# Step orders of two pipelined local transformers, a gelu wait order, and the last chunk of each layer normalisation

## The edit

In the two local transformers the lists of steps of all five engines are in a new order, and so are the rings of banks that go with them; the sync engine's reload of W1 and W2 is taken one iteration later in its list. Some steps move over the boundary of an iteration, with a lag that is one less. The wait of gelu for the up product stands ahead of its wait for the down product. In `normalise`, which runs ahead of seven sublayers, the inverse roots are spread to chunks 0 and 3 first, then to 1 and 2; ScalarE copies those of chunk 3 from PSUM to SBUF, and GpSimd multiplies chunk 3 by them, while VectorE multiplies chunks 0 to 2.

```diff
--- before.py
+++ after.py
@@ -181,6 +181,7 @@
 
 SEED = float(0x5F3759DF)
 ROOT_STEPS = 8
+SPREAD_PAIRS = ((0, 3), (1, 2))
 SMALL = 0.1875
 SMALL_SEED = 1577244204.0
 HALF = P // 2
@@ -262,8 +263,8 @@
         p_bc = m.ps("p_bc", [P, NC, BANK])
         p_var, p_rootT, p_idle = p_bc[:, NC - 1, 0:P], p_bc[:, NC - 2, 0:P], p_bc[:, 0, :]
         p_weights = p_bc[:, 1, :]
-        cleared, centred, squared, summed, kept, roots, turned, copied, spread = (
-            net.sem(f"{tag}_ln_{n}") for n in ("cleared", "centred", "squared", "summed", "kept", "roots", "turned", "copied", "spread"))
+        cleared, centred, squared, summed, kept, roots, turned, copied, spread, moved = (
+            net.sem(f"{tag}_ln_{n}") for n in ("cleared", "centred", "squared", "summed", "kept", "roots", "turned", "copied", "spread", "moved"))
         x = net.xT[:, :, :].rearrange("p b l -> p (b l)")
         z = net.zT[:, :, :].rearrange("p b l -> p (b l)")
         part = lambda t, q: t[:, q * BANK:(q + 1) * BANK]
@@ -284,6 +285,9 @@
             if late_pool:
                 pool.wait_ge(roots, 1 + ROOT_STEPS)
                 late_pool(pool)
+            pool.wait_ge(moved, 1)
+            pool.wait_ge(kept, NC)
+            nc.gpsimd.tensor_tensor(part(z, NC - 1), part(z, NC - 1), part(sq, NC - 1), ALU.mult)
 
         @block.tensor
         def _(pe):
@@ -312,7 +316,7 @@
             pe.wait_ge(copied, 1)
             if weights:
                 pe.wait_ge(weights.ready, 1)
-            for pair in ((0, 1), (2, 3)):
+            for pair in SPREAD_PAIRS:
                 for j in range(NT):
                     for q in pair:
                         rows = slice(GAP * q, GAP * (q + 1))
@@ -335,6 +339,8 @@
             nc.scalar.activation(rootT[:, :], p_rootT, ACT.Copy).then_inc(copied, 1)
             for q in range(NC // 2, NC):
                 keep(q)
+            act.wait_ge(spread, 1)
+            nc.scalar.activation(part(sq, NC - 1), p_bc[:, NC - 1, :], ACT.Copy).then_inc(moved, 1)
 
         @block.vector
         def _(dve):
@@ -345,9 +351,9 @@
             dve.wait_ge(cleared, 1)
             dve.wait_ge(roots, 1)
             inverse_root(nc, dve, roots, 1, var[:, :, :], seed[:, :, :], by_tile(root[:, :]), [t[:, :, :] for t in tmp])
-            for q in range(NC):
+            for q in range(NC - 1):
                 dve.wait_ge(kept, q + 1)
-                dve.wait_ge(spread, q // 2 + 1)
+                dve.wait_ge(spread, 1 if q == 0 else 2)
                 nc.vector.tensor_tensor(part(z, q), part(z, q), p_bc[:, q, :], ALU.mult)
     net.release_past()
 
@@ -861,9 +867,9 @@
 
 
 PAIRS_OF_BANKS = [("qk", 4, 1), ("probs", 5, 1), ("score", 4, 0), ("qk", 4, 2), ("probs", 5, 2), ("qk", 4, 3),
-         ("probs", 5, 3), ("probs", 4, 0), ("score", 4, 1), ("score", 4, 2), ("score", 4, 3), ("qk", 3, 0)]
-PROJECTIONS = [("rotated", 3, 1), ("rotated", 3, 2), ("v_ready", 4, 1), ("rotated", 3, 3), ("rotated", 3, 4), ("rotated", 3, 5),
-         ("rotated", 3, 6), ("rotated", 3, 7), ("v_ready", 4, 2), ("v_ready", 4, 3), ("v_ready", 3, 0), ("rotated", 2, 0)]
+         ("probs", 5, 3), ("probs", 4, 0), ("qk", 3, 0), ("score", 4, 1), ("score", 4, 2), ("score", 4, 3)]
+PROJECTIONS = [("rotated", 3, 3), ("v_ready", 4, 2), ("v_ready", 4, 3), ("rotated", 3, 4), ("rotated", 3, 5), ("rotated", 3, 6),
+         ("rotated", 3, 7), ("rotated", 2, 0), ("v_ready", 3, 0), ("v_ready", 3, 1), ("rotated", 2, 1), ("rotated", 2, 2)]
 QK_COUPLES = QK_UNITS // 2
 
 FREED = {"score": "exped", "probs": "probs_copied", "qk": "qk_copied"}
@@ -1099,10 +1105,10 @@
 
             def iteration(run):
                 run(move_v, 0, 0)
+                run(next_w1, 2, 0)
+                run(next_w2, 2, 0)
                 run(next_wo, 1, 0)
-                run(next_w1, 1, 0)
                 run(next_wqkv, -1, 0)
-                run(next_w2, 1, 0)
 
             load_rest(sp)
             sp.wait_ge(s["wqkv_in0"], 16 * WPARTS)
@@ -1175,20 +1181,20 @@
                 run(scale, 4, 2)
                 run(scale, 4, 3)
                 run(norm_p, 5, 2)
+                run(add_parts, 3, 0)
                 run(norm_p, 5, 3)
-                run(add_parts, 3, 0)
+                run(add_parts, 3, 1)
+                run(norm_p, 5, 4)
                 run(scale, 4, 6)
-                run(norm_p, 5, 4)
-                run(add_parts, 3, 1)
+                run(add_parts, 3, 2)
+                run(norm_p, 5, 5)
+                run(norm_p, 5, 6)
                 run(scale, 4, 7)
-                run(norm_p, 5, 5)
-                run(add_parts, 3, 2)
                 run(std, 6, 0)
                 run(spread_std, 6, 0)
+                run(norm_p, 5, 7)
                 run(add_parts, 3, 3)
-                run(norm_p, 5, 6)
                 run(add_parts, 3, 4)
-                run(norm_p, 5, 7)
                 run(norm_p, 4, 0)
                 run(norm_p, 4, 1)
                 run(add_parts, 3, 5)
@@ -1354,43 +1360,43 @@
                 ins.then_inc(s["down_ready"], 1)
 
             def iteration(run):
-                run(out_project, 6, 0)
-                run(project, 3, 1)
-                run(out_project, 6, 1)
-                run(project, 3, 2)
                 run(turn_qk, 4, 1)
                 run(turn_probs, 5, 1)
-                run(project_v, 4, 1)
+                run(project, 3, 3)
                 run(centre, 6, 0)
                 run(score, 4, 0)
+                run(project_v, 4, 2)
                 run(weigh, 5, 0)
                 run(variance, 6, 0)
-                run(project, 3, 3)
+                run(project_v, 4, 3)
                 run(project, 3, 4)
                 run(weigh, 5, 1)
-                run(spread, 6, 0)
                 run(turn_qk, 4, 2)
                 run(turn_probs, 5, 2)
+                run(spread, 6, 0)
                 run(project, 3, 5)
+                run(project, 3, 6)
+                run(turn_qk, 4, 3)
+                run(turn_probs, 5, 3)
                 run(up, 6, 0)
-                run(turn_qk, 4, 3)
-                run(project, 3, 6)
                 run(weigh, 5, 2)
                 run(project, 3, 7)
-                run(turn_probs, 5, 3)
+                run(up, 6, 1)
                 run(turn_probs, 4, 0)
-                run(up, 6, 1)
-                run(project_v, 4, 2)
+                run(turn_qk, 3, 0)
+                run(project, 2, 0)
+                run(up, 6, 2)
                 run(score, 4, 1)
                 run(score, 4, 2)
-                run(up, 6, 2)
-                run(project_v, 4, 3)
+                run(project_v, 3, 0)
                 run(weigh, 5, 3)
                 run(down, 6, 0)
-                run(project_v, 3, 0)
-                run(project, 2, 0)
+                run(project_v, 3, 1)
                 run(score, 4, 3)
-                run(turn_qk, 3, 0)
+                run(project, 2, 1)
+                run(out_project, 5, 0)
+                run(out_project, 5, 1)
+                run(project, 2, 2)
 
             pipeline(pe, iteration)
             warm(nc, net, tb[0][0][:, :], 3)
@@ -1450,56 +1456,56 @@
                 nc.scalar.activation(xn[:, :], fb[:, L:2 * L], ACT.Identity, bias=cols[:, e // B, 8:9]).then_inc(s["xn_ready"], 1)
 
             def gelu(e, par, j):
-                if j == 0 and e == 0:
-                    act.wait_ge(s["cols_in"], 16 * 9)
+                act.wait_ge(s["up_ready"], 3 * e + (1 if j < 2 else 2))
                 if j == 0:
                     need(act, s["down_ready"], e)
-                act.wait_ge(s["up_ready"], 3 * e + (1 if j < 2 else 2))
+                    if e == 0:
+                        act.wait_ge(s["cols_in"], 16 * 9)
                 nc.scalar.activation(g[0:FT[j], j, :], fb[0:FT[j], j % 2 * L:(j % 2 + 1) * L], ACT.Gelu,
                                      bias=cols[0:FT[j], e // B, 3 + j:4 + j]).then_inc(s["gelu_ready"], 1)
 
             def iteration(run):
+                run(copy_probs, 5, 0)
+                run(copy_probs, 5, 1)
+                run(copy_qk, 4, 0)
+                run(copy_qk, 4, 1)
+                run(square, 3, 0)
                 run(exps, 5, 2)
-                run(copy_v, 5, 3)
                 run(exps, 5, 3)
+                run(copy_v, 4, 0)
                 run(exps, 5, 4)
                 run(exps, 5, 5)
-                run(copy_v, 4, 0)
-                run(square, 3, 0)
+                run(copy_v, 4, 1)
+                run(square, 3, 1)
                 run(exps, 5, 6)
                 run(exps, 5, 7)
-                run(square, 3, 1)
-                run(copy_qk, 4, 0)
-                run(copy_qk, 4, 1)
                 run(square, 3, 2)
                 run(copy_qk, 4, 2)
                 run(copy_qk, 4, 3)
+                run(square, 3, 3)
+                run(square2, 6, 0)
                 run(copy_probs, 5, 2)
                 run(copy_probs, 5, 3)
-                run(square2, 6, 0)
-                run(copy_v, 4, 1)
```

(52 more changed lines are left out.)

## The computation

```python
def _layernorm(x, axis=-1, eps=1e-05):
    m = jnp.mean(x, axis=axis, keepdims=True)
    v = jnp.var(x, axis=axis, keepdims=True)
    return (x - m) / jnp.sqrt(v + eps)

# local transformer: DEPTH = 6, HEADS = 16, DIM_HEAD = 64, WINDOW = 32
def attn_layer(x, Wqkv, qs, ksc, Wo):
    q, k, v = jnp.split(x @ Wqkv, 3, -1)          # split into heads
    q = l2norm(q) * qs
    k = l2norm(k) * ksc
    q = q * cos * scale + rotate_half(q) * sin * scale
    k = k * cos * inv + rotate_half(k) * sin * inv
    out = local_attention(q, k, v)                # masked softmax over the own and the previous window
    return out @ Wo

def ffn_layer(x, g, bln, W1, b1, W2, b2):
    xn = (x - mu) / jnp.sqrt(var + 1e-05) * g + bln
    a, gate = jnp.split(xn @ W1 + b1, 2, -1)
    return a * jax.nn.gelu(gate, approximate=False) @ W2 + b2

for i in range(DEPTH):
    x = attn_layer(shift_tokens(x), Wqkv[i], q_scale[i], k_scale[i], Wo[i]) + x
    x = ffn_layer(shift_tokens(x), ln_g[i], ln_b[i], W1[i], b1[i], W2[i], b2[i]) + x
```

## The kernel as it stood

| | us |
|---|---|
| median of 3 runs | 4160.24 (4156.2 to 4161.15) |
| profiled execution, its own time | 4153.05 |
| its span | 4151.3 |
| TensorE (PE) matmuls busy | 3819.6 (92%) |
| VectorE (DVE) busy | 3628.6 (87%) |
| ScalarE (ACT) busy | 3311.8 (80%) |
| GpSimd (POOL) busy | 3092.3 (74%) |
| one item of a local transformer in the steady state, from a projection group at 999.89 to the same one at 1031.32 | 31.43 |

### Its profile

One profiled execution on the slowest core, in us unless ns is written; L12 is line 12 of the kernel. 1 busy time (PEld: TensorE's weight loads), 2 busy tenths in 40 slices (PEclk: granted clock), 3 DMA queues, 4 the chain that ended last, 5 costly groups with the idle time before them and its releaser, 6 DMA issues. The chain is left out here.

```text
span 4151.3 us, 141232 instructions
## 1 busy us (share of the span) xinstructions
PE 3819.6 (92%) x52643; PEld 2278.6 (55%) x52643; DVE 3628.6 (87%) x11433; ACT 3311.8 (80%) x10465; POOL 3092.3 (74%) x3901
## 2 busy tenths in 40 slices
PE   5888889999999999999867999999999999996686
PEld 2333356666666666666553666666666666663464
DVE  7999899999999999999477999999999999984646
ACT  6888589999999999999515999999999999983122
POOL 3999788888888888888396888888888888862324
PEclk8999999999999999999998999999999999997888
DMA  1000111111111111111002111111111111110000
GB/s 29 1 1 1 48 25 26 50 33 28 53 28 43 41 36 38 30 41 26 20 0 58 31 28 43 38 43 33 38 43 28 50 33 31 30 33 3 6 3 11
DMA packets 78607, 122.74 MB, mean 30 GB/s; under 512 B 26024, under 2 KB 47204, under 8 KB 77924
## 3 DMA queue, kind: packets, MB, share of 16 engines
q1 hardware_dynamic: 77924, 113.71, 10.2%
HBM read 35.56 MB, written 1.05 MB: 9 GB/s over the span
## 5 line engine op out<-in xcount | busy, mean ns | idle before, releaser
L1123 POOL TENSOR_TENSOR local_qk<-local_qk,local_rb 128x512 f32<-128x512 f32 x768 | 977.4, 1278 | 228.5 <-DVE local_rb L1532 228.0
L1420 ACT ACTIVATE local_pr<-local_tb,local_nmax 128x96 f32<-128x96 f32 x3072 | 1002.2, 355 | 126.7 <-DVE local_nmax L1551 116.1
L1551 DVE CUSTOM_DVE_ANT_0 local_tb<-local_tb,local_mask,local_rinv 128x96 f32<-128x96 f32 x3072 | 785.4, 319 | 78.6 <-PE local_tb L1253 75.5
L1228 PE MATMUL local_pj<-local_wqkv,local_xs 128*64 128x512 f32 x3072 | 797.6, 609 | 29.0 <-DVE local_xs L1516 15.0
L1157 POOL TENSOR_TENSOR local_pr<-local_pr,local_rsum 128x384 f32<-128x384 f32 x768 | 622.8, 827 | 194.9 <-DVE local_rsum L1558 194.9
L1420 ACT ACTIVATION_READ_ACCUMULATOR local_pr<-local_tb,local_nmax 128x1 f32 x3072 | 676.5, 221 | 0.0
L1529 DVE TENSOR_TENSOR local_qk<-local_pj,local_rope 128x512 f32<-128x512 f32 x768 | 524.0, 682 | 97.7 <-ACT local_sq L1403 94.4
L1403 ACT ACTIVATE local_sq<-local_pj 128x512 f32<-128x512 f32 x768 | 472.6, 615 | 111.5 <-PE local_pj L1228 111.5
L1532 DVE TENSOR_TENSOR local_rb<-local_pj,local_rope 128x512 f32<-128x512 f32 x768 | 523.3, 681 | 0.7 <-POOL local_qk L1123 0.7
L1539 DVE TENSOR_REDUCE local_ss<-local_sq 128x8 f32<-128x512 f32 x768 | 519.3, 677 | 0.0
L1277 PEld LDWEIGHTS local_ob<-local_prT,local_v 128*64 128x64 f32 x12288 | 414.9, 138 | 175.5 <-issue 163.0
(11 more groups left out here) (450 smaller groups left out, 7283.0 us busy)
## 6 DMA issues: line engine op xcount, KB each, us to landing
local_v<-local_v SPq DMA_DIRECT2D x288, 256.0 KB, 3.9
local_wqkv<-L_ffn_Wqkv_dram SPq DMA_DIRECT2D x72, 256.0 KB, 3.1
local_wo<-L_ffn_Wo_dram SPq DMA_DIRECT2D x12, 512.0 KB, 4.1
local_w<-L_ffn_W_dram SPq DMA_DIRECT2D x12, 341.0 KB, 3.0
mamba_parts<-mamba_in_low SPq DMA_DIRECT2D x24, 64.0 KB, 2.0
local_w<-L_ffn_W_dram SPq DMA_DIRECT2D x12, 128.0 KB
y_dram<-store_xtok SPq DMA_DIRECT2D x4, 256.0 KB, 2.8
local_oT<-rope_dram SPq DMA_DIRECT2D x2, 256.0 KB, 2.7
```

What stands on the lines that cost most here:

```text
L1123: nc.gpsimd.tensor_tensor(qk[:, u, :], qk[:, u, :], rb[:, u % 2, :], ALU.add).then_inc(s["summed"], 1)
L1228: ins = nc.tensor.matmul(bank[own, :], xs[:, par, u // 4 * P + own.start:u // 4 * P + own.stop], wqkv[:, dep % 2, u % 4 * BANK:(u % 4 + 1) ...
L1420: ins = nc.scalar.activation(pr[:, (NU * c + k) % PR_RING, i, WIN:WIN + KW], scores[:, i * KW:(i + 1) * KW], ACT.Exp, scale=-1.0, bias=nma ...
L1551: ins = nc.vector.tensor_tensor_reduce(at, at, mask[:, k // 4, :], rinv[:, par, head:head + 1], 3.0e38, ALU.add, ALU.min, nmax[:, k, i:i + 1])
```

## Timing with the edit

About level: a run takes 0.35% less time than it did.

The changed kernel took 4143.62 us (median of 5 runs, 4142.19 to 4143.79), the kernel before 4156.2 us beside it (4152.55 to 4161.15). The ratio is 0.9965, with a 95% interval of 0.9954 to 0.9977: about 14 us, or 0.35%, faster (12.6 us between the two medians). The profiled execution took 4143.62 us with a span of 4141.8.

A forecast was written before the change was run, and what follows sets the result against it. The prediction took TensorE to bound the kernel in the local transformers; 4160.2 us less 9 for the orders and 2.5 for the normalisations gave about 4149 us, range 4122 to 4172.

The forecast's parts named there:

- the orders: Local transformers' 96 sequences: fewer tile-shape changes on TensorE save about 0.09 us a sequence, 9 us in all.
- What bounds the kernel: Local transformers: TensorE has no idle time in a steady 340 us; VectorE is busy 318.71, ScalarE 317.69, GpSimd 275.54.
- The gap at a change of tile shape: TensorE, local transformers: each change costs about 0.09 us; seven into score or transposes stay, the direct score-to-transpose step goes.
- The order of gelu's waits: ScalarE's gelu: the other order costs nothing while the up product is there before ScalarE is.
- The prediction's own way to a slower kernel: A 0.2 us score or transpose wait reaches TensorE each sequence: 19 us more, less 2.5, about 4177; slower by over 0.2%: 0.22.
- The normalisation: Sharing chunk multiplication ends normalisations 0.5 us earlier, five times, 2.5 us; the two ahead of local transformers may gain nothing.
- Filling and draining: Filling and draining may shift the forecast time by a few us.

## Review

### Why the prediction was right in its sum and wrong in some of its steps

**The main cause.** The kernel got 0.35% faster because TensorE, which has no idle time in the steady state of the local transformers, spends 31.23 us on an item in place of 31.42, with the same matmuls. The saving is in the gaps where it goes from one kind of group to another. With everything but the new normalisation the kernel took 4141.95 us where the kernel before took 4155.96 (ratio 0.9968, 0.9957 to 0.9979). The prediction said 4149 us from 4160.2, that is 11 us; 4143.62 beside 4156.2, or 14 us by the ratio, is inside its range and on its side. That the sum came so near is in part luck. It put 9 us on the orders, which gave 14 by themselves, and 2.5 on the normalisation, which gave nothing on top of them; and the 14 are what is left of some 18 (96 items of 0.19 us) after losses that it did not price.

**What bounds the kernel: right.** The prediction took TensorE for the limit in the local transformers. It was 340.00 of 340 us busy before and after, in a stretch in the middle of the first one. ScalarE's busy time rose there from 317.69 to 322.45 us, and the item got shorter all the same.

**The gap at a change of tile shape: right in kind and in number, half the size.** The prediction took 0.09 us for one such change, from projection to score (0.95 us to the next start) against projection to projection (0.86), and counted one change less, because a score no longer stands right before the transposes of q and k. Measured, an item lost 0.19 us. The count was right: seven runs of scores or transposes before and after, and only the direct step gone. All groups of the ordinary shape (128*64: projections, weighting with v, output, up and down products, and the small products of the feed-forward's normalisation) took 23.56 us of an item before and 23.54 after. The price was read only from the gap ahead of such a group, and the groups themselves got shorter too. The last score with the transposes behind it took 0.87 + 0.64 us; now the score takes 0.82 and the transposes, behind other transposes, 0.59, which is 0.10 less. And the transposes of q and k that stood alone at 0.64 us now have transposes behind them and take 0.55. So the term had to be read from the groups' own distances, beside each neighbour.

Moving one of those transposes one projection earlier in the new order, so that two neighbours fell apart, raised an item from 31.23 to 31.62 us and the kernel to 4178.65 us: 0.29 us of that in the four groups concerned, with no wait of a matmul, and 0.10 in the two groups behind, where a longer wait for gelu may play a part. The opposite test, one join in the kernel before, was tried in two ways and says nothing of its worth: the kernel took 4242.33 and 4200.27 us, because TensorE then waited up to 0.7 and 0.4 us an item for a bank that ScalarE was still copying out. The Trainium skill, "TensorEngine Tiling (Array Packing)", section Key Properties, says that a change of the tiling mode drains TensorE. The trace agrees in kind, with 0.96 us from a projection to a transpose against 0.86 to another projection, and the measured gaps are what was used here.

**The order of gelu's waits: wrong.** The prediction put it at nothing, on the condition that the up product is there before ScalarE is. That condition holds in the kernel before (product done by 1028.84, ScalarE there at 1029.39), but not in the new order of work, in which the product ends about 0.7 us after ScalarE is free (at 1033.54 against 1032.83 us in the trace). Two waits stand ahead of gelu, for the down product and for the up product, and the load of gelu's table, 1.28 us, was held by the one listed second. With the old order it waits for the up product, with ScalarE idle for 0.97 us; with the new one it runs beside that product. Undone by itself in the changed kernel it cost 0.71 us an item and 73 us in all (4216.9 us); done by itself in the kernel before it was worth nothing (4156.99 beside 4156.85). So the new orders of work would have been a loss of 1.4% without this one line, and the two parts can't be priced one by one. The prediction's own way to a slower kernel was a wait of 0.2 us an item on a score or a transpose that reaches TensorE; with the old order of gelu's waits a wait did reach TensorE, at an up product, and it cost 0.7 us. The Trainium skill, "ScalarE: Activation LUTs", section What ACT_TABLE_LOAD costs, gives about 1283 ns for the load; the trace agrees with 1283 ns. In the same section the Trainium skill adds about 1380 ns of drain for each switch to a different set. The trace shows no such time here: the copy ahead ends at 1032.83, the load starts at 1032.85, and the first gelu at 1034.14.

**The normalisation: mechanism right, its place in the sum not.** The prediction had VectorE multiply three chunks while ScalarE and GpSimd take care of the fourth, and expected 0.5 us for each of five normalisations, 2.5 us, and perhaps nothing for the two ahead of the local transformers. From the first multiplication to the next stage it went from 2.74 to 2.18 us, 0.56 less, and ahead of the first local transformer, from the first multiplication to the first projection, from 3.79 to 3.20 (494.44 - 490.65, 495.15 - 491.95), though GpSimd has other late work there. Alone it made the kernel about 4 us faster (ratio 0.999, 0.9982 to 0.9999). On top of the new orders it can't be seen (4143.62 us with it, 4141.95 without). The traces show where part of it went. With the old orders, the first item of the two local transformers reached its variance 0.5 and 1.3 us earlier with the new normalisation than with the old one (97.4 and 98.0 us after the normalisation's variance, in place of 97.9 and 99.3). With the new orders it did not (101.9 and 100.6, in place of 101.7 and 100.5). What holds it there was not tested.

**Filling and draining: noted, not priced.** The prediction left them at a few us. From the normalisation to the first item's variance the two local transformers took 4.0 and 1.4 us longer. This comes with the new orders and not with the normalisation, as the kernel with everything but the new normalisation shows nearly the same (3.8 and 1.2); which step of them costs it was not tested. In the last layer VectorE adds each result to the residual stream. This addition of 0.75 us now reaches TensorE, and four periods in each local transformer are 31.93 us in place of 31.23, 5.6 us in all. In the kernel before the same addition cost nothing, as those periods are 31.42 like the rest. That the addition does it was tested with the old order of gelu's waits: there the same periods are 32.80 us with it and 31.94 without it, like all others. So each local transformer gained about 7.5 us in its 40 periods before these four, lost 2.0 in the four (31.93 against 31.42), gained 2.4 and 2.1 in the last three, when few items are left, and lost the filling.

### What to carry to other kernels

On a full engine, count what a group takes from its start to the next one's, beside each neighbour. Equal work in a better sequence gave 0.19 us a round here, and a bank or an input needed too early lost 0.5 to 0.9. Where an activation needs a new table and has two waits, try the one that ends last in the first place, and check by the timeline that the load runs under it. After a reorder, look at the rounds that differ (first, last, those with an extra operation), since the slack that hid them may be gone.

### What the runs showed of the hardware

- Of two waits ahead of gelu, the table load was held by the one listed second and not by the one listed first. Swapping the two in the changed kernel made the difference between 0.97 us of idle time ahead of the load and none.
- A transpose group of 16 matmuls took 0.64 us from start to start between groups of other shapes, 0.55 with transposes behind it, and 0.59 to 0.60 with transposes ahead of it only. A projection between two transpose groups took 1.01 us, against 0.86 between groups of its own shape.
- GpSimd multiplied 128x512 values in 1.26 us while VectorE multiplied three chunks in 1.88, or 0.63 each, as fast as before beside an idle GpSimd (2.48 / 4 = 0.62).
